# Query weights folded before the queries, one order table per engine, and expert positions behind one shared part

**Profile.** One profiled execution on the slowest core, in us unless ns is written; L12 is line 12 of the kernel. 1 busy time (PEld: TensorE's weight loads), 2 busy tenths in 40 slices (PEclk: granted clock), 3 DMA queues, 4 the chain that ended last, 5 costly groups with the idle time before them and its releaser, 6 DMA issues.

```text
span 715.2 us, 14853 instructions
## 1 busy us (share of the span) xinstructions
PE 651.5 (91%) x5860; PEld 457.7 (64%) x5860; DVE 392.3 (55%) x541; ACT 365.5 (51%) x540; POOL 192.4 (27%) x154
## 2 busy tenths in 40 slices
PE   5899899999999999999999999989978988898457
PEld 4776576777777777777777777985556856632111
DVE  1977677767767767767777675341137836100001
ACT  2453476677666676667577666861217842110000
POOL 2430134343443434344334334440002210000000
PEclk9999999999999999999999999999999989999768
DMA  8914691423324224224306215009970051399990
GB/s 362 418 51 95 144 335 41 108 45 70 77 49 88 49 49 88 53 46 99 76 12 132 51 32 113 2 10 416 417 288 1 0 207 60 136 397 419 416 391 34
DMA packets 25112, 105.13 MB, mean 147 GB/s; under 512 B 3697, under 2 KB 6897, under 8 KB 19185
## 3 DMA queue, kind: packets, MB, share of 16 engines
q1 hardware_dynamic: 25072, 104.57, 44.7%
HBM read 77.29 MB, written 0.52 MB: 109 GB/s over the span
## 4 chain that ended last, share of the span: by engine, by line
PE 61%; DVE 17%; issue 9%; DMA 6%; ACT 4%; SPq 3%; POOL 1%; DVEq 0%; ACTq 0%
DVE arena L748 8%; PE psO L1040 6%; PE psM L989 6%; DMA arena<-w_exp 6%; PE psO L1031 5%; PE psO L1032 5%; PE psS L1018 5%; PE psS L1019 5%; PE psO L1111 4%; DVE arena L711 3%; SPq L374 3%; PE psO L944 3%; PE psO L976 2%; PE psS L1253 2%; PE psO L978 2%
## 5 line engine op out<-in xcount | busy, mean ns | idle before, releaser
L711 DVE TENSOR_REDUCE arena<-psM 128x2 f32<-128x1024 f32 x128 | 156.7, 1224 | 79.4 <-PE psM L989 79.2
L440 POOL TENSOR_TENSOR arena<-arena 128x1024 bf16<-128x1024 f32 x64 | 138.4, 2163 | 144.7 <-ACT arena L539 140.6
L538 ACT ACTIVATE arena<-psS 128x1024 bf16<-128x1024 f32 x128 | 132.2, 1032 | 26.0 <-PE psS L1019 13.8
L1031 PE MATMUL psO<-arena 128*128 128x129 bf16 x1024 | 132.8, 220 | 1.5 <-ACT arena L538 1.2
L539 ACT ACTIVATE arena<-psS 128x1024 f32<-128x1024 f32 x128 | 132.5, 1035 | 0.0
L1032 PE MATMUL psO<-arena 128*128 128x128 bf16 x1024 | 132.3, 220 | 0.0
L1018 PE MATMUL psS<-arena 128*128 128x256 bf16 x512 | 120.5, 273 | 1.4 <-DVE arena L722 1.4
L1019 PE MATMUL psS<-arena 65*128 65x256 bf16 x512 | 120.8, 273 | 0.0
L1031 PEld LDWEIGHTS psO<-arena 128*128 128x128 bf16 x1024 | 99.1, 98 | 20.9 <-issue 12.7
L1032 PEld LDWEIGHTS psO<-arena 128*128 128x128 bf16 x1024 | 99.3, 97 | 6.7
L748 DVE TENSOR_TENSOR arena<-arena 128x1024 bf16<-128x1024 f32 x64 | 82.2, 1285 | 20.7 <-ACT arena L539 20.7
(11 more groups left out here) (192 smaller groups left out, 766.8 us busy)
## 6 DMA issues: line engine op xcount, KB each, us to landing
arena<-w_exp SPq DMA_DIRECT2D x32, 1024.0 KB, 17.3
arena<-arena SPq DMA_DIRECT2D x96, 256.0 KB, 3.8
arena<-w_exp SPq DMA_DIRECT2D x32, 512.0 KB, 17.9
arena<-w_pair SPq DMA_DIRECT2D x8, 1088.0 KB, 16.6
arena<-w_o SPq DMA_DIRECT2D x1, 4096.0 KB, 21.1
arena<-ctx SPq DMA_DIRECT2D x4, 512.0 KB, 13.4
arena<-rope SPq DMA_DIRECT2D x4, 512.0 KB, 14.1
arena<-w_shared_in SPq DMA_DIRECT2D x1, 2048.0 KB, 8.7
```

What stands on the lines that cost most here:

```text
L440: nc.gpsimd.tensor_tensor(p_lo[:, s % 2, :], p_f[:, s % 2, :], p_hi[:, s % 2, :], ALU.subtract).then_inc(s_plo[0], 1)
L538: nc.scalar.activation(p_hi[:, s % 2, :], psS[s % 2][:, :], ACT.Exp).then_inc(s_phi, 1)
L711: nc.vector.reduce_max(maxes[:, :, st, c], psM[:, :].rearrange("p (j n) -> p j n", j=2), AX.X).then_inc(s_mfree, 1)
L1031: mm(psC[:, st, :], ph, vx[:, GROUP * g + i, 0:CW], start=g == 0 and i == 0 and st == 0, stop=False, skip_group_check=True)
```

**Timings so far.**

| what | before |
|---|---|
| time, median of 3 (lowest to highest) | 714.37 us (714.17 to 716.49) |
| profiled execution: time; span | 717.11 us; 715.2 us |
| PE, DVE, ACT, POOL busy in the span | 91%, 55%, 51%, 27% |
| first score matmul of the attention loop | starts at 85.29 us |
| PE busy in 10-20, 20-30, 30-40, ... 70-80 us | 9.99, 6.77, 9.21, 9.95, 9.90, 9.90, 9.35 us |
| rope in the prologue: DVE L682 + L686; POOL L417 | 5.3 + 5.7 us; 12.1 us |
| DMA share in 620-630, 630-640, ... 680-690 us | 0.68, 0.98, 1.01, 1.03, 1.02, 1.01, 1.03 |

**Reference program.**

```python
q_hk = (hidden_q @ Wq.T).reshape(b, s, H, K)              # H 16, K 128
q_big = jnp.einsum('bshk,hkq->bshq', q_hk, w_kc_q)        # q: 384
kv_rope = kv_c * cos[None] + _rotate_half(kv_c) * sin[None]
q_r = jnp.einsum('bshq,hqr->bhsr', q_big, W_qr)           # r: 64
k_r = jnp.einsum('bld,hdr->bhlr', kv_rope, W_kr)
attn = jax.nn.softmax(jnp.einsum('bhsr,bhlr->bhsl', q_r, k_r), axis=-1)
ctx_c = jnp.einsum('bhsl,bld->bhsd', attn, kv_rope)
out = jnp.einsum('bhsd,hkd->bshk', ctx_c, w_kc_kv).reshape(b, s, H * K) @ Wo.T
...
Xp = x[slots_token].reshape(E, C, d)
G = jnp.einsum('ecd,edi->eci', Xp, W_gate)
U = jnp.einsum('ecd,edi->eci', Xp, W_up)
Y = jnp.einsum('eci,eid->ecd', jax.nn.silu(G) * U, W_down)
shared = jax.nn.silu(x @ shared_gate.T) * (x @ shared_up.T) @ shared_down.T
```

**Modification.** The prologue folds the three weights first: per pair, b is the product of the last two, a is Wq (laid out untransposed) times b, and the queries of both heads come from one product of a with the normalised x. Each engine has its own order table. The swapped rope products move from GpSimd to VectorE and are added in place; the low part of the values moves from VectorE to GpSimd; keys of the first pair use one PSUM bank, maxima from the fourth on alternate between two. Loads are reordered: the first pair's weights lead, most constants come last. In the expert stage one shared part runs ahead of the positions, the others between the groups; each group's down product follows its own gate and up product; expert 12's load moves behind the first reload of the ring.

```diff
-W_PAIR = DC * 2 * K + (CQ // P) * 2 * K + (CQ // P) * 2 * R
+W_PAIR = 2 * D + (CQ // P) * 2 * K + (CQ // P) * 2 * R
 
 
...
-def before_loop():
...
-BEFORE = before_loop()
...
+PE_BEFORE = order("b0 a0 x0 x1 q0 b1 rope0 a1 b2 q1 k0 a2 rope1 b3 q2 a3 b4 m0 k1 rope2 a4 b5 rope3 k2 m1 q3 m2 k3 a5 "
+                  "m3 m4 q4 m5 k4 b6 m6 m7 q5 m8 k5 m9 a6 m10 k6 b7 m11 m12 q6 k7 m13 a7 m14 m15 q7")
+ACT_BEFORE = order("b0 std0 std1 a0 x0 x1 wkr0 q0 v0 b1 rope0 a1 v1 b2 q1 k0 a2 v2 rope1 b3 q2 v3 a3 b4 k1 rope2 a4 b5 rope3 "
+                   "k2 q3 k3 a5 q4 k4 b6 q5 k5 a6 k6 b7 q6 k7 a7 q7")
+DVE_BEFORE = order("rows0 q0 rows1 rope0 rows2 q1 k0 rows3 q2 rope1 m0 k1 rope2 rope3 k2 m1 m2 q3 k3 m3 m4 m5 q4 k4 m6 m7 m8 q5 "
+                   "k5 m9 m10 k6 m11 m12 q6 m13 k7 m14 m15 q7")
...
+        q_hi = cut(NPAIR * T // 2).bitcast(BF16).rearrange("p (n s) -> p n s", n=NPAIR)
+        q_lo = cut(NPAIR * T // 2).bitcast(BF16).rearrange("p (n s) -> p n s", n=NPAIR)
+        b_sb = cut(2 * P).rearrange("p (b r) -> p b r", b=2)
+        a_sb = cut(2 * D).rearrange("p (b n) -> p b n", b=2)
+        cut(2048 - 2 * P - 2 * D)
...
+        def maxima_bank(q, m):
+            return psS[0] if isinstance(q, int) and q == 0 and m > 2 and m % 2 else psM
+
+
...
             load_pair(0)
+            sp.dma_start(x, a["x"].rearrange("a (s p) d -> p (a s) d", p=P)).then_inc(ld_x, 16)
+            sp.dma_start(const[:, 0:C_MASK], a["const"][:, 0:C_MASK]).then_inc(ld_const, 16)
+            load_context(0)
             load_pair(1)
-            load_context(0)
-            load_context(1)
-            load_pair(2)
-            load_context(2)
-            load_context(3)
             sp.dma_start(wkr_in, a["w_kr"]).then_inc(ld_wkr, 16)
-            for n in range(3, NPAIR):
+            for n in range(1, 4):
+                load_context(n)
+                load_pair(n + 1)
+            for n in range(5, NPAIR):
                 load_pair(n)
+            sp.dma_start(const[:, C_MASK:C_END], a["const"][:, C_MASK:C_END]).then_inc(ld_const, 16)
 
...
+            sp.wait_ge(qhi_done, 1)
+            sp.wait_ge(qlo_done, 1)
+            sp.wait_ge(vlo_done, 4)
+            sp.wait_ge(krT_done, 4)
...
-            sp.wait_ge(sh_mm, SH_EARLY)
-            load_whole(RING_MID + 1)
...
+                if g == 0:
+                    sp.wait_ge(sh_mm, SH_FREES)
+                    load_whole(RING_MID + 1)
...
+            pool.wait_ge(wkr_split, 1)
+            nc.gpsimd.tensor_tensor(wkr_lo, wkr_in, wkr_hi, ALU.subtract).then_inc(wkr_split, 1)
+            pool.wait_ge(wkr_split, 2)
 
...
+            for n in range(4):
+                t = slice(8 * n, 8 * n + 8)
+                pool.wait_ge(vhi_done, n + 1)
+                nc.gpsimd.tensor_tensor(vx[:, t, K + 1:VW], ctx_in[:, t, :], vx[:, t, 0:K], ALU.subtract).then_inc(vlo_done, 1)
+            pool.wait_ge(vlo_done, 4)
...
+                for half in range(2):
+                    o, i = slice(64 * half, 64 * half + 64), slice(64 - 64 * half, 128 - 64 * half)
+                    nc.vector.tensor_tensor(turned[:, :, o].rearrange("p t (i e) -> p t i e", e=2), ctx_in[:, t, i].rearrange("p t (i e) -> p t i e", e=2),
+                                            rope[:, t, 1, 32 * half:32 * half + 32].unsqueeze(3).to_broadcast([P, 8, 32, 2]), ALU.mult).then_inc(rot_done, 1)
+                dve.wait_ge(rot_done, 2 * n + 2)
+                link(nc.vector.tensor_tensor(ctx_in[:, t, :].rearrange("p t (i e) -> p t i e", e=2), ctx_in[:, t, :].rearrange("p t (i e) -> p t i e", e=2),
                                              rope[:, t, 0, :].unsqueeze(3).to_broadcast([P, 8, 64, 2]), ALU.mult))
-                dve.wait_ge(rot_done, 2 * n + 2)
-                nc.vector.tensor_tensor(kr[:, n % 2], kr[:, n % 2], kr2[:, n % 2], ALU.add).then_inc(kr_done, 1)
+                nc.vector.tensor_tensor(ctx_in[:, t, :], ctx_in[:, t, :], turned, ALU.add).then_inc(kr_done, 1)
+                dve.wait_ge(kr_done, n + 1)
 
...
+                wq = w[:, 0:2 * D].rearrange("p (j d) -> p j d", j=2)
+                wk = w[:, 2 * D:2 * D + 3 * 2 * K].rearrange("p (c k) -> p c k", c=3)
+                wr = w[:, 2 * D + 3 * 2 * K:W_PAIR].rearrange("p (c r) -> p c r", c=3)
+                if what == "b":
+                    pe.wait_ge(ld_pair[n % PAIR_BUFS], 16 * (n // PAIR_BUFS + 1))
+                    wait(pe, b_copied, n)
+                    for j in range(2):
+                        for c in range(3):
+                            last = mm(psF[0][:, R * j:R * j + R], wk[:, c, K * j:K * j + K], wr[:, c, R * j:R * j + R], start=c == 0, stop=c == 2)
                     last.then_inc(b_mm, 1)
+                elif what == "a":
+                    pe.wait_ge(b_copied, n + 1)
+                    wait(pe, a_copied, n)
+                    for i in range(2):
+                        for c in range(DC):
+                            o = P * c + R * i
+                            last = mm(psO[0][:, o:o + R], wq[:, i, P * c:P * c + P], b_sb[:, n % 2, R * i:R * i + R], start=True, stop=True)
+                    last.then_inc(a_mm, 1)
                 else:
-                    pe.wait_ge(b_copied, h + 1)
-                    pe.wait_ge(qhk_copied, h + 1)
-                    mm(psF[h % 2][:, T:2 * T], b_dup[:, h % 2, :], qhk[:, h % 2, :], start=True, stop=True).then_inc(q_mm, 1)
+                    pe.wait_ge(a_copied, n + 1)
+                    pe.wait_ge(ln_T, TT)
+                    wait(pe, qhi_done, n)
+                    wait(pe, qlo_done, n)
+                    for i in range(DC):
+                        last = mm(psF[1][:, 0:T], a_sb[:, n % 2, P * i:P * i + P], xnT[:, i, :], start=i == 0, stop=i == DC - 1)
+                    last.then_inc(q_mm, 1)
 
...
-            for i in range(SH_EARLY):
-                shared_hidden(i)
+            shared_hidden(0)
             pe.wait_ge(sel_done, 1)
+            pe.wait_ge(ld_const, 32)
...
-            gate_up(0)
-            for i in range(SH_EARLY, DC):
-                shared_hidden(i)
-            weights_by_slot()
-            for g in range(1, NG):
+            for g in range(NG):
                 gate_up(g)
-                if g % 3 == 1 and g > 1:
-                    combine(g // 3 - 1)
-                down(g - 1)
-                if g <= DC:
-                    shared_out(g - 1)
-            hidden_back(NG - 1)
-            down(NG - 1)
+                if g == 0:
+                    shared_hidden(1)
+                elif g == 1:
+                    shared_hidden(3)
+                elif g < 2 + DC:
+                    shared_out(g - 2)
+                elif g == 6:
+                    combine(1)
+                hidden_back(g)
+                if g == 3:
+                    combine(0)
+                down(g)
+                if g == 0:
+                    shared_hidden(2)
+                elif g == 1:
+                    weights_by_slot()
             combine(TRIOS - 1)
```

More of the change, by code:

```diff
@@ L78, with order @@
 ENTRY, STEADY, LAST_BUT_ONE, LAST = plan(True, True), plan(False, True), plan(False, False), [[[], []]] * SLOTS
-def before_loop():
[L82 to L107, removed]
-BEFORE = before_loop()
+def order(text):
+    steps = []
+    for step in text.split():
+        what = step.rstrip("0123456789")
+        steps.append((what, int(step[len(what):])))
+    return steps
+PE_BEFORE = order("b0 a0 x0 x1 q0 b1 rope0 a1 b2 q1 k0 a2 rope1 b3 q2 a3 b4 m0 k1 rope2 a4 b5 rope3 k2 m1 q3 m2 k3 a5 "
[4 more added lines that the diff above has]
+                   "k5 m9 m10 k6 m11 m12 q6 m13 k7 m14 m15 q7")
 PAIR_BUFS = 6
@@ L273, in layer @@
         ones_done, wkr_split = sem("ones_done"), sem("wkr_split")
-        b_mm, b_copied, qhk_mm, qhk_copied, q_mm, qhi_done, qlo_done = (
-            sem(n) for n in ("b_mm", "b_copied", "qhk_mm", "qhk_copied", "q_mm", "qhi_done", "qlo_done"))
+        b_mm, b_copied, a_mm, a_copied, q_mm, qhi_done, qlo_done = (
+            sem(n) for n in ("b_mm", "b_copied", "a_mm", "a_copied", "q_mm", "qhi_done", "qlo_done"))
         s_scores, s_phi, s_pf, s_hi, s_pv, s_out = (
@@ L346, in queries_of @@
                     wait_apart(sp, s_scores, (q - 1) * SLOTS + HALF * (j + 1), sp_passed)
-                    sp.dma_start(q1[:, j, :], q1_all[:, bass.ds(q * 2 + j, 1), :].rearrange("p a s -> p (a s)")).then_inc(q_copied[j], 16)
-                    sp.dma_start(q2[0:R, j, :], q2_all[0:R, bass.ds(q * 2 + j, 1), :].rearrange("p a s -> p (a s)")).then_inc(q_copied[j], 16)
+                    src = slice(R * j, R * j + R)
+                    for to, of in ((q1[0:R], q_hi), (q1[R:2 * R], q_hi), (q2[0:R], q_lo)):
+                        sp.dma_start(to[:, j, :], of[src, bass.ds(q, 1), :].rearrange("p a s -> p (a s)")).then_inc(q_copied[j], 16)
                 keys_of(0, 0)
@@ L408, in _ @@
         def _(pool):
[L409 to L419, removed]
+            pool.wait_ge(wkr_split, 1)
```

(206 more changed lines are left out.)

67 lines of the change are left out of this document (27 added, 40 removed).

**Predicted.** VectorE was taken to become the prologue's limit, and the weight stream to end the expert stage. Gains of 18 (prologue), 1.5 (stream) and 2.5 us (tail) sum to 22 us, giving 692 us, range 684 to 702 us.

**After the run.** Change in run time: -2.6%.

| | before | after |
|---|---|---|
| time, median (lowest to highest) | 714.27 us (712.41 to 716.49) | 695.69 us (695.4 to 697.28) |
| ratio, 95% interval | | 0.9743, 0.9712 to 0.9775 |
| profiled execution: time; span | 717.11; 715.2 us | 695.87; 694.0 us |
| first score matmul of the loop | 85.29 us | 71.57 us |
| second residual ahead of the expert stage | 594.03 us | 581.13 us |

The change took about 18.6 us off. The profiled execution of before lies 2.8 us above its median, so the spans differ by more, 21.2 us. Between the two traces the prologue is 13.7 us shorter, the stretch from there to the expert stage 0.8 us longer, and the expert stage with its tail 8.3 us shorter.

What follows compares the result with a forecast made beforehand.

Steps and rivals of the forecast that it cites:

- TensorE sheds about 28 us and VectorE becomes the limit: Prologue: new products at 9.4 and 9.1 us replace 36.5 and 10.3 us on TensorE; VectorE then has near 54 us.
- The loop starts 18 us earlier, at 67 us: Attention loop's start: VectorE from 7 us, 54 us of in-order work, 6 us of hand-offs; near 67 us, not 85.3.
- busy almost without a break: Ahead of the attention loop, before the change: TensorE taken as nearly always busy until the first score matmul at 85.3 us.
- The expert stage gains 4 us: Expert stage and its tail: 1.5 us gained in the weight stream and 2.5 us behind the last weights.
- Both terms: Expert stage: the weight stream's gain of 1.5 us and the tail's gain of 2.5 us.
- The stream's end, 1.5 us earlier: Expert weight stream: freed slots come 5.3 us earlier, expert 12's load joining it costs about 3.8 us; 1.5 us gained.
- The tail: Behind the last weights: a combine and a down product leave, 3.8 us; about 1.2 us activation exposed; 2.5 us gained.
- The strongest way to slower: Prologue: pair, key and maximum chains on one bank each stop overlapping; loop at 93 us, 718 us; slower 0.03.
- one term that was 4 to 5 us too large: The prologue's term in the sum: the attention loop starts 18 us earlier.

**Why the prediction was right, and where its sum was wrong.**

**Main cause.** The kernel became 18.6 us faster, 714.27 to 695.69 us. The prologue gave 13.3 us of it (10.8 to 15.9; measured with the old expert stage put back into the new kernel, ratio 0.9813) and the expert stage 4.8 us (3.3 to 6.2; measured with the new stage alone in the old kernel, ratio 0.9933). In the prologue TensorE has less to do for the queries, and it waits less: its busy time ahead of the attention loop fell from 70.6 to 61.3 us, its idle time from 14.7 to 10.3 us. With some query products done twice, 7.8 us of them, the loop started at 78.1 us; it starts at 71.6 us after the change and at 85.3 us before it. So the smaller work is worth somewhat more than half of the prologue's gain by the traces.

**"TensorE sheds about 28 us and VectorE becomes the limit": wrong.** The prediction took the number of new products from the program (64 and 32) and multiplied it by a mean per record of the trace, but one float32 product leaves two records. The new work was 17.1 and 17.6 us, not 9.4 and 9.1 us; by the same sums TensorE shed 12.5 us, by its busy time 9.3 us, and by evenly running pieces, 5.66 against 4.80 us per pair of heads, 6.9 us. The count of a known line would have shown it: 16 heads with 4 query products each are 64, and the row says x128. With 128 and 64 records the prediction's own means give 18.8 and 18.2 us, 9.8 us shed and a loop that starts near 75.5 us; it started at 71.6 us. So TensorE stayed the limit. Without the 5.2 us of swapped rope products that VectorE had taken over, the time did not fall (696.35 us) and the loop started only 0.9 us earlier; with 8.1 us less of TensorE's first fold the loop started 5.2 us earlier, and then VectorE stood in the chain.

**"The loop starts 18 us earlier, at 67 us": 13.7 us by the traces, at 71.6 us.** The 67 us were a sum over VectorE: a start at 7 us, 54 us of work and 6 us for hand-offs. The first two were near (7.3 and 51.3 us), but VectorE was idle for 13.1 us, because TensorE, not VectorE, set the pace for most of the prologue. So it was in part luck that the sum missed by no more than 4.6 us. The prediction also took TensorE for busy almost without a break, where it stood idle for 14.7 us. Of that, 4.1 us were waits for roped context (3.5 and 0.6 us). VectorE began the rope only at 19.1 us, behind the first query in the order that all engines shared, though the rows had landed by 14.0 us; it begins at 12.2 us now, and TensorE's waits for it are gone. TensorE's first work also starts 1.6 us earlier. What the orders and the loads gave each was not measured.

The granted clock does not explain this gain. Before, TensorE stood still from 25.9 to 28.6 us, and from 30 to 32 us the granted clock was 0.50 (1.2 GHz); six records took 2.56 us there, where eight take 1.73 us later. But with the new expert stage alone, so with the old prologue, the granted clock stayed at 1.00 up to the loop, and the loop started at 84.7 us all the same.

**"The expert stage gains 4 us": right, 4.8 us.** The mechanism held. The positions no longer wait 5.35 us for TensorE; with three shared parts put back ahead of them the kernel took 700.58 us, and the stream's end moved from 98.1 to 103.7 us behind the start of the stage. Both terms were small by the traces. The stream's end, 1.5 us earlier by the prediction, came 101.8 and 101.6 us behind the start of the stage in the two profiles with the old stage, and 98.1 to 98.5 us behind it in four with the new one, so over 3 us earlier. In a fifth, the new stage alone in the old kernel, it was 99.9 us; there the 16 product records that gather the tokens for the experts took 6.28 us, not 4.59 us as before and after the change, and the granted clock fell to 0.50 (1.2 GHz) in them. The tail lost 3.3 us, where 2.5 us was predicted, and 1.3 us more in this pair of traces through the first products behind the stream, whose time differs from one execution to the next (4.96 to 6.61 us). These sums are larger than the 4.8 us timed; the profiled execution of before was 2.8 us longer than its median, which may be the reason.

**The strongest way to slower, chains that stop overlapping on single banks: did not happen.** The longest wait of TensorE for a bank to come free was 1.2 us.

The total was right, 692 us against 695.7 us, because the range had room for one term that was 4 to 5 us too large.

**What to carry to other kernels.**

Before a price per record is multiplied by a count of the program, check on a line that is in both how many records one product leaves. A narrow product is not cheaper in proportion to its width: price it from a row of the same width. And when work is taken off a busy engine, look at its waits too: with 7.3 of TensorE's 9.3 us put back, the loop here still started 7.2 of 13.7 us earlier. One of those waits came from an order table shared by all engines, in which work whose data had landed stood behind work that was not ready.

**What the runs showed that was not expected.**

A float32 product of 64 columns costs half of one of 256 columns, not a quarter. Where TensorE runs evenly, 16 records take 1.73 us, 0.108 us each, and 8 take 1.78 us, 0.22 us each. The weight loads of the narrow line are busy for almost as long as its products (after, 0 to 80 us):

```profile
L949 PEld LDWEIGHTS psO<-arena 128*128 128x128 f32 x128 | 16.8, 209 | 1.3 <-ACT arena L507 0.5 <-issue 0.5
```

The Trainium skill, "TensorE: Matmul & The Clock Gate", section "LDWEIGHTS (loading the stationary operand)", gives the time of a load as columns / 1.2 ns, which is 107 ns for 128 columns. The pace of 0.108 us per record agrees with it here; that the loads set this pace was not tried, and the records of the loads themselves are longer (209 ns in the mean) and overlap. It does not hold for every load of 128 columns in this trace: the bf16 products of the attention loop, each with a load of its own, start 0.06 us apart (L1035 and L1036).

At the start of the kernel the same pieces took twice as long as later, while the granted clock of the records stood at 1.00 (the upper level) for 0 to 20 us. After, in the chain:

```profile
8.96 3.68 PE psO L949 x16
...
15.11 3.75 PE psS L957 x8
```

They take 1.73 and 1.78 us later on. TensorE had waited until 5.8 us. The pieces up to 20.7 us took some 6 us more than the same pieces later (1.5, 2.0, 2.0 and 0.6 us); before the change, the three slow pieces from 10.0 to 17.1 us took 3.0 us more (2.0, 0.6 and 0.4 us). In the run with the old expert stage put back, the pieces stayed slow to 25.7 us with the granted clock at 1.00, and the loop started at 73.9 us. So in these runs the durations show a slow start that the granted clock does not. Why was not tried.
